# Routed expert blocks after a graph layer: earlier sending of token records, address calculation ahead of the half tiles, and three moved stages

## The edit

GpSimd sends the records of all four graphs of a group in one step (part 1 of four) where it sent two in part 1 and two in part 2. VectorE's last routing stage (route_rest) moves from the middle of part 1 to the end of part 0. Ahead of each of the eight column blocks c of a half tile's up block, TensorE's program calls for the addresses of all its weight blocks, and likewise in the down block. The down block of tile 0 moves from step 17, after up block 1, to step 16, after up block 0 and that step's graph work. The down block of the last tile writes to a free half of the graph layer's bank and no longer waits until the result ahead of it has been read.

```diff
+        def y_bank(tile):
+            return psa[:].rearrange("p (h d) -> p h d", h=2) if tile == NF - 1 else psy
...
-                if st.t % GROUP in (1, 2):
-                    first = st.t % GROUP * 2 - 2
-                    goff = GROUP + st.t % 4 - first
-                    if st.at(goff, GRAPHS):
-                        if first == 0:
-                            wait_alone(pool, routed, st.val(goff, GROUP, 1, 1))
-                        records_out(st, goff, st.slot(goff, 8) // GROUP)
-                        records_out(st, goff - 1, st.slot(goff, 8) // GROUP)
+                if st.t % GROUP == 1 and st.at(GROUP + 1, GRAPHS):
+                    off = GROUP + 1
+                    wait_alone(pool, routed, st.val(off, GROUP, 1, 1))
+                    for graph in range(GROUP):
+                        records_out(st, off - graph, st.slot(off, 8) // GROUP)
...
-                if part == 1 and st.at(GROUP + 1, GRAPHS):
-                    route_rest(st, GROUP + 1)
...
                     full_tiles(Chain(st, GROUP, TOP + SOFT + PLACE))
+                    route_rest(st, GROUP)
...
+            def up_address(experts_of, h, k, dc, c):
+                return w_block(experts_of[h], k, dc * DFF + c * P, P)
+            def up_addresses(tile, c):
+                for h in range(len(parts_of(tile))):
+                    for dc in range(DC):
+                        for k in range(2):
+                            pe.lower_ap(up_address(experts[tile], h, k, dc, c), for_matmul_weights=True)
+            def down_addresses(tile, c):
+                for e in experts[tile]:
+                    for k in range(2):
+                        pe.lower_ap(w_block(e, 2 + k, c * D, D))
...
+            def down_block(tile):
+                slot = tile % 2
+                if tile == 0:
+                    pe.wait_ge(w_lo, 2 * E)
+                    pe.wait_ge(w_lo_act, 2 * E)
+                elif tile == NF - 1:
+                    pe.wait_ge(amax_done, GRAPHS)
+                else:
+                    pe.wait_ge(y_read, tile)
+                for c in range(FC):
+                    if c % 2 == 0:
+                        pe.wait_ge(h_done, FC // 2 * tile + c // 2 + 1)
+                    halves = halves_of(tile)
+                    if tile >= WHOLE:
+                        down_addresses(tile, c)
...                                    # the products as before, into y_bank(tile)
+                        if st.t - off >= WHOLE:
+                            up_addresses(st.t - off, c)
...
-                off = LAG + 1
-                if st.at(off, NF):
...                                    # the down block in place
+                if st.t == LAG:
+                    down_block(0)
+                if st.at(LAG + 2, NF - 1):
+                    down_block(st.t - LAG - 1)
```

More of the change, by code:

```diff
@@ L916, in body @@
                     for h in range(len(e)):
-                        ins = dve.scalar_tensor_tensor(res[:, slot, h:h + n], psy[:, h:h + n], 1 / (HS * WS),
+                        ins = dve.scalar_tensor_tensor(res[:, slot, h:h + n], y_bank(st.t - off)[:, h:h + n], 1 / (HS * WS),
                                                        b2_bc[:, bass.DynSlice(e[h], 1), :].broadcast_to([P, n, D]),
@@ L1043, in whole_list @@
                 pe.matmul(ps_list, ones[0:E, 0:1], entries[:], start=True, stop=True).then_inc(list_psum, 1)
+            def down_block(tile):
[13 more added lines that the diff above has]
+                        down_addresses(tile, c)
+                    mats = [[w_block(e, 2 + k, c * D, D)
+                             for k in range(2)] for e in experts[tile]]
+                    for n, (k, kw) in enumerate(((0, 0), (1, 0), (0, 1))):
+                        for h in range(halves):
+                            ins = pe.matmul(y_bank(tile)[:, h, :],
+                                            hidden[:, slot, k, c * SLOTS + h * P:c * SLOTS + (h + 1) * P],
+                                            mats[h % len(mats)][kw],
+                                            start=c == 0 and n == 0 and h == 0, stop=c == FC - 1 and n == 2 and h == halves - 1)
+                ins.then_inc(y_psum, 1)
             def body(st):
```

## What the kernel has to compute

```python
def gnn(x, adj, b):                       # x: layernorm, [128, 128, 256]
    A = C = einsum('od,bdn->bon', adj, x); C += b
    pre = A[:, :, None, :] + (C - A)[:, :, :, None]
    return max(relu(pre), axis=-1)
def moe(xf, Wr, br, W1, b1, W2, b2):      # xf: layernorm, [16384, 256]; E=8, K=2
    topk_p, topk_i = top_k(softmax(xf @ Wr + br), 2)
    pos = rank of the token among those of its expert; keep = pos < 5120
    expert_in[e, pos] = xf[tok]
    h = gelu(expert_in @ W1[e] + b1[e])   # 256 -> 1024
    y = h @ W2[e] + b2[e]                 # 1024 -> 256
    return sum over the two experts of y * normalized weight
x = x + gnn(layernorm(x)); x = x + moe(layernorm(x))
```

## Baseline

| | |
|---|---|
| TensorE matmul busy | 1535.5 us, 97% |
| TensorE weight loads busy | 1332.9 us, 84% |
| VectorE busy | 1002.6 us, 63% |
| ScalarE busy | 995.2 us, 63% |
| GpSimd busy | 844.5 us, 53% |
| chain that ended last | TensorE 92%, issue 2%, VectorE 2%, DMA 2% |
| up and graph blocks (L983) | ps_all x6816, 735.6 us; idle before 3.7, of it 3.5 for xt from records |
| down blocks (L1117) | psy x6312, 711.1 us; idle before 1.2, of it 1.1 for VectorE's res (L917) |
| routing logits (L983, psl) | x512, 31.9 us; idle before 24.4, for ScalarE's xta |

### Its profile

One profiled execution on the slowest core, in us unless ns is written; L12 is line 12 of the kernel. 1 busy time (PEld: TensorE's weight loads), 2 busy tenths in 40 slices (PEclk: granted clock), 3 DMA queues, 4 the chain that ended last, 5 costly groups with the idle time before them and its releaser, 6 DMA issues.

```text
span 1590.9 us, 50021 instructions
## 1 busy us (share of the span) xinstructions
PE 1535.5 (97%) x14511; PEld 1332.9 (84%) x14511; DVE 1002.6 (63%) x3594; ACT 995.2 (63%) x2205; POOL 844.5 (53%) x796
## 2 busy tenths in 40 slices
PE   5679999999999999999999999999999999999995
PEld 2358888888888888888888888888888888888884
DVE  6876667667676666766666666676676666543332
ACT  7776666666666666666666666666666666455552
POOL 2635665655555566565555556666555555532222
PEclk9899999999999999999999999999999999999998
DMA  8855655566655566665555567565655645532322
GB/s 297 274 148 105 116 116 113 112 110 112 100 115 99 110 119 113 116 113 110 108 103 112 99 113 119 110 119 105 117 103 109 109 92 101 103 56 42 43 39 25
DMA packets 335463, 175.96 MB, mean 111 GB/s; under 512 B 248496, under 2 KB 324848, under 8 KB 335088
## 3 DMA queue, kind: packets, MB, share of 16 engines
q1 hardware_dynamic: 274560, 86.75, 28.7%
q0 software_dynamic: 50160, 69.24, 24.2%
q10 hardware_dynamic: 10496, 16.78, 3.1%
HBM read 35.93 MB, written 87.60 MB: 78 GB/s over the span
## 4 chain that ended last, share of the span: by engine, by line
PE 92%; DVE 2%; DMA 2%; issue 2%; ACT 1%; POOL 0%; POOLq 0%; SPq 0%; DVEq 0%; ACTq 0%
PE ps_all L983 44%; PE psy L1117 43%; PE psa L983 2%; DMA out<-res,tok 1%; PE ps_all L1032 1%; PE psl L983 1%; DMA w_bytes<-in_L_ffn_W 0%; ACT w_bytes L513 0%; PE pss L1043 0%; DMA records<-rec,dest 0%; PE pss L1038 0%; ACT xta L551 0%; DVE amax L967 0%; POOL records L453 0%; DMA xt<-records 0%
## 5 line engine op out<-in xcount | busy, mean ns | idle before, releaser
L983 PE MATMUL ps_all<-xt,w_bytes 128*128 128x256 f16 (+1 forms) x6816 | 735.6, 265 | 3.7 <-DMA xt<-records 3.5
L476 POOL DMA_INDIRECT out<-res,tok x263 | 424.3, 1613 | 579.8 <-DVE res L928 468.7
L1117 PE MATMUL psy<-w_bytes,hidden 128*128 x6312 | 711.1, 273 | 1.2 <-DVE res L917 1.1
L983 PEld LDWEIGHTS ps_all<-xt,w_bytes 128*128 x6816 | 638.5, 98 | 81.7 <-issue 6.5
L1117 PEld LDWEIGHTS psy<-w_bytes,hidden 128*128 128x128 f16 x6312 | 609.3, 98 | 75.6 <-issue 1.7
L942 DVE SCALAR_TENSOR_TENSOR hidden<-h,hidden 128x512 f16<-128x512 f32 x528 | 341.8, 689 | 444.5 <-ACT hidden L601 443.5
L587 ACT ACTIVATE h<-ps_all,b_col 128x256 f32<-128x256 f32 (+1 forms) x1136 | 432.3, 459 | 234.9 <-PE ps_all L983 171.0
L453 POOL DMA_INDIRECT records<-rec,dest x256 | 269.3, 1052 | 99.9 <-issue 78.6
L601 ACT ACTIVATE hidden<-h 128x512 f16<-128x512 f32 x528 | 306.3, 641 | 0.0
L555 ACT ACTIVATE shift<-amax,gb_col 128x1 f32<-128x1 f32 x128 | 37.7, 294 | 176.3 <-DVE amax L967 176.3
L445 POOL TENSOR_SCALAR var_eps<-mv 128x1 f32<-128x1 f32 x128 | 120.0, 938 | 49.3 <-DVE mv L641 49.0
(11 more groups left out here) (138 smaller groups left out, 755.7 us busy)
## 6 DMA issues: line engine op xcount, KB each, us to landing
xin<-in_x SPq DMA_DIRECT2D x64, 256.0 KB, 3.5
out<-xin SPq DMA_DIRECT2D x128, 128.0 KB, 2.3
w_bytes<-in_L_ffn_W ACTq DMA_DIRECT2D x14, 1024.0 KB, 6.1
out<-res,tok POOLq DMA_INDIRECT x263
records<-rec,dest POOLq DMA_INDIRECT x256, 2.8
xt<-records SPq DMA_TRANSPOSE x142, 4.1
hidden<-in_L_ffn_W ACTq DMA_DIRECT2D x2, 1024.0 KB, 6.1
meta<-records SPq DMA_DIRECT2D x121, 9.0 KB, 3.3
```

Of the source, the lines that this page charges most:

```text
L476: pool.indirect_dma_start(out=out, out_offset=bass.IndirectOffsetOnAxis(ap=tok[:, st.slot(off, 8), h:h + 1], axis=0), in_=res[:, slot, h, ...
L983: ins = pe.matmul(psum, a, b, start=n == 0, stop=n == len(parts) - 1)
L1117: ins = pe.matmul(psy[:, h, :], hidden[:, slot, k, c * SLOTS + h * P:c * SLOTS + (h + 1) * P], mats[h % len(mats)][kw], start=c == 0 and n ...
```

## A guess before measuring

TensorE, busy 97% of the span, was taken to bound the kernel from the first tiles to the half tiles. The sum was 1592.6 - 1 (first tiles) - 6.5 (half tiles) = 1585 us, range 1574 to 1594.

## Timing with the edit

Run time stayed within half a per cent, down by 0.35%.

The kernel takes 1587.19 us after the change (median of six, 1585.26 to 1588.97) against 1592.89 us before it (median of six on the same chip): ratio 0.9965, 95% interval 0.9953 to 0.9977, so 5.7 us less. The profiled execution took 1585.26 us; its span is 1583.4 us, 7.5 us shorter than the one before. Behind this small number stand two large ones of opposite sign.

A forecast was written before the change was run, and what follows sets the result against it.

The forecast's parts named there:

- Half tiles: Up blocks of half tiles: 81 ns per matmul against 59 per load; up to 21 us possible, a third counted, 6.5 us.
- Whole tiles: Groups after the first tiles: the moved routing stage stays behind busy TensorE and gives nothing.
- The eight records in one step: Groups after the first tiles: sending eight records in one step stays behind busy TensorE and gives nothing.
- First tiles: Gap ahead of tile 1: down block 0 ends near 112 us, up block 2 starts near 118; gain about 1 us.
- The end: Down block 131 loses a 1.1 us wait, but GpSimd's chain of additions hangs on tile 129: no gain.

## Looking back

### Why the time came out in the range, and which steps were wrong

The forecast was 1585 us in a range of 1574 to 1594, by two small gains, about 1 us at the first tiles and 6.5 us in the half tiles, and nothing elsewhere. The measured 1587.19 us lie in it, but not by that sum: a gain of 22.4 us from the half tiles' addresses and a loss of 14.9 us from the moved routing stage (each measured alone) nearly cancelled, and the forecast had the one too small by a factor of over three and didn't have the other. That the time fell into the range is luck: with the 21 us that the forecast itself named as the bound of the gain, in place of 6.5, its sum would have been 1571 us, below the range, and without the moved stage the changed kernel did take 1570.51 us.

- **Half tiles: the right mechanism, mis-sized.** The forecast saw that a half tile's up block took 81 ns for each matmul (7.79 us for 96) while 33 weight loads elsewhere ran at 59 ns each, put the bound of the gain at 21 us, and then counted on a third of it, because the same addresses would still be calculated. What ran instead: the 62 register instructions recorded between a block's matmuls gave way to 14 fused ones ahead of groups of twelve, the block took 5.36 us from its start to the next block's, 56 ns for each matmul, and nothing of the lengthening stayed behind. As the block has 96 loads for its 96 matmuls in both kernels, 81 ns was the pace with register instructions between the matmuls, and not that of the loads. With the calls for the addresses alone added to the kernel before, it took 1569.81 us, 22.4 us less. The bound was near the answer; the discount of two thirds had no row behind it.
- **Whole tiles: wrong.** The forecast said that the moved routing stage would stay behind busy TensorE and cost nothing. It is VectorE's work, and VectorE was busy only 63% of the span; but the place mattered. In its new place, at the end of the first of a group's four steps, the stage stands ahead of the read of the result bank, which had 1.70 us to spare (732.14 to 733.84 us) before TensorE's next down block needed the bank. The stage takes 2.32 us, and the read came behind it. TensorE then waited 28 times for the bank, 14.2 us in all, up to 1.2 us at once, and the stretch of whole tiles grew by 15.9 us. In its old place the stage ran in the next step, from 735.43 us on, 3.3 us behind that read, between two instructions for low parts. This is the main cause that the change gave only 5.7 us: moved alone it made the kernel 14.9 us slower (1607.13 us), and with the stage alone put back the changed kernel took 1570.51 us, 16.7 us less, and one wait of 0.6 us for the bank was left.
- **The eight records in one step: right.** Their cost was taken as nothing. With the records sent in two steps again, the changed kernel took 1585.61 us (1584.68 to 1588.69) against 1587.19 (1585.26 to 1588.97), which is no difference.
- **First tiles: about 1 us was expected, nothing came.** The moved first down block waits 3.38 us for the low parts of tile 0, where up block 1 had waited 3.46 us for its records, and then runs at a mean granted clock of 0.75 for 6.98 us, as up block 1 had (0.76). The forecast let the block run to about 112 us at full pace, a quarter of its 5.40 us behind its last inputs at 109.6 us, which makes 111 and not 112, and left out that the slow start would move along with the gap. The inputs were there by 110.00 us, but the next block started only at 113.38 us, as the granted clock was 0.50 for the first three microseconds of the block (15 matmuls in 3.04 us); from the start of the first block behind the gap to up block 2 it is 12.76 us before and after. These are single executions. From the beginning of the gap to up block 2 the profiles show 16.2 us before the change and 16.1 to 16.2 in the three kernels with the moved block, but 18.2 and 17.5 us in the two other kernels that left it in its old place (those with the addresses alone and with the routing stage alone moved). So it stays open whether the move gives something in some executions; the times of the whole kernels show no gain from it (1570.51 us with it and 1569.81 without, both with the addresses and with the routing stage in its old place).
- **The end: right.** The last down block's wait of 1.1 us is gone and nothing follows from it: the additions, each some 4.4 us behind the one before, end the kernel, and in the changed kernel the last one starts at 1575.93 us, ten microseconds after TensorE has finished (1565.46 us).
- **No stall at the addresses called for in a row.** After the change the 96 weight loads of a half up block run in one piece of 5.46 us with no idle time before it, and a half tile's down block takes 5.40 us as before.

What stays open is whether the gain of the half tiles comes from fewer register instructions or from their place ahead of twelve matmuls; the change does both at once, and no run kept them apart. Of the 15.9 us that the whole tiles lost, the recorded waits cover 14.2; the other 1.7 are not accounted for.

### What to carry to other kernels

Before an instruction sequence is moved on an engine with spare time, look at what it is put in front of, and compare its length with the slack of that one hand-over (here 2.32 us against 1.70 us); the engine's busy share, 63% here, did not show it. Where matmuls are short and each address comes from a register, compare the time for each matmul with the best that the same trace shows (here 81 ns against 59 for a load), list the sequencer's own instructions between them (62 for 96 matmuls), and try the addresses calculated together ahead of a run of matmuls (56 ns). And a net result of a third of a per cent deserves a table of block starts: two effects of a per cent and more may be hidden in it, as the 22.4 and 14.9 us here.

### What the runs showed of the hardware

On TensorE's sequencer a register instruction of these blocks took 32 ns, and 62 of them in a block of 96 matmuls of 128 columns went with a lengthening from 5.36 to some 7.8 us, about what their sum of 1.98 us makes and a little more. Among matmuls of 256 columns the same instruction cost nothing that shows: the 48 matmuls of a half tile's down block took 5.40 us with 32 of them, and 5.40 us with eight fused ones in their place. A fused one took 42 to 98 ns in the up blocks, and two of them did the eight addresses of a column block. Why the same instructions show beside the shorter matmuls and not beside the longer ones, no run here shows.

The lowered clock behind a wait of about 3.4 us followed whichever block came first after it, an up block before (0.76) and a down block after (0.75), each 6.98 us where a block of its kind takes 5.40: filling the gap with work that itself had to wait did not keep the clock here.
